# A transformer block on 8 cores: the last column chunk closes with 16 depth tiles, and the norm's Newton steps move to VectorE

### What is the reference?

```python
# --- layer 0 (seq_postln) ---
x = _layernorm(x + _L0_attn_ref(x, WQ, bQ, WK, bK, WV, bV, proj), axis=-1)
x = _layernorm(x + _L0_ffn_ref(x, gate_w, up_w, down_w, gate_scale, up_scale, down_scale), axis=-1)

def _L0_ffn_ref(x, gate_w, up_w, down_w, gate_scale, up_scale, down_scale):
    def _quantized_matmul(x, w, scale):
        wq = w.astype(jnp.float8_e4m3fn).astype(x.dtype)
        return jnp.einsum('bsi,io->bso', x, wq) * scale
    gate = jax.nn.silu(_quantized_matmul(x, gate_w, gate_scale))
    up = _quantized_matmul(x, up_w, up_scale)
    return _quantized_matmul(gate * up, down_w, down_scale)      # (tokens x 6144) @ (6144 x 2048)

def _layernorm(x, axis=-1, eps=1e-5):
    m = jnp.mean(x, axis=axis, keepdims=True)
    v = jnp.var(x, axis=axis, keepdims=True)
    return (x - m) / jnp.sqrt(v + eps)
```

### Which lines change?

The number of depth tiles in the closing part becomes one number for each column chunk (8, 8, 8, 16), so the outer part of the last column chunk has 32 depth tiles and its closing part 16. Since the closing part takes its tiles from those held in SBUF, the last column chunk starts at depth tile 16 and not at tile 8. The eight Newton computations of the second norm are issued by VectorE, right after the aggregation of the statistics; GpSimd has them no more. The first norm's stay on GpSimd.

```diff
-NCOUTER = 8
-D_ORDER = list(range(NCOUTER, IC)) + list(range(NCOUTER))
+NC = [8, 8, 8, 16]
+D_ORDER = [list(range(n, IC)) + list(range(n)) for n in NC]
+NI = [IC - n for n in NC]
+DT0 = [sum(NI[:q]) for q in range(4)]
...
-            for ix in range(NIOUT):
-                t, i = hq * IC + ix, D_ORDER[ix]
+            for ix in range(NI[hq]):
+                t, i = hq * IC + ix, D_ORDER[hq][ix]
...
-                for ix in range(NIOUT, IC):
+                for ix in range(NI[hq], IC):
...
+    def rstd_of(e, mv, out_rstd, out_nmr):
+        e.drain()
+        e.tensor_scalar(VE, mv[:, 1:2], EPS, None, ADD)
+        e.drain()
+        e.tensor_scalar(YR.bitcast(I32), VE.bitcast(I32), -0.5, RSQRT_MAGIC, MUL, ADD)
+        e.tensor_scalar(NH, VE, -0.5, None, MUL)
+        for _ in range(3):
+            e.drain()
+            e.tensor_scalar(TR, YR, YR, NH, MUL, MUL)
+            e.drain()
+            e.tensor_scalar(YR, TR, 1.5, YR, ADD, MUL)
+        e.drain()
+        e.tensor_copy(out_rstd, YR)
+        return e.tensor_scalar(out_nmr, mv[:, 0:1], YR, -1.0, MUL, MUL)
...
                 if hq == 3:
                     stats(3, c)
-                    need(e, s_ln2, c - 1)
                     e.drain()
-                    e.bn_aggr(MV[c % 2], BST2[:, c]).then_inc(s_mv2, 1)
+                    e.bn_aggr(MV[0], BST2[:, c])
+                    need(e, s_y, c - 1)
+                    rstd_of(e, MV[0], RSTD[c % 2], NMR[c % 2]).then_inc(s_ln2, 1)
...
-        for c in range(8):
-            e.wait_ge(s_mv2, c + 1)
-            rstd_of(MV[c % 2], c, s_ln2, s_y)
```

### Where does the old version spend its time?

The page is one execution under the profiler, slowest core; times in us unless marked ns, Lnnn a source line. Parts: engine busy times, 40 slices in busy tenths (PEclk is TensorE's granted clock), DMA queues, the critical chain, the costliest instruction groups (busy, mean ns, idle before and its releaser), DMA issues.

```text
span 2562.7 us, 30719 instructions; the slowest of 8 cores (2541.0 to 2562.7 us)
## 1 busy us (share of the span) xinstructions
PE 2419.3 (94%) x11056; PEld 1087.3 (42%) x11056; DVE 1562.1 (61%) x2078; ACT 226.0 (9%) x326; POOL 74.1 (3%) x226
## 2 busy tenths in 40 slices
PE   8999776589999999999999999999998999999996
PEld 3444332234444444444444444444443444444442
DVE  7765566327566566566566566556567494784852
ACT  3132032210000000000000000000000000000002
POOL 0000001110000000000000000000000000000003
PEclk9999887799999999999999999999999999999998
DMA  9877656652122112223222222222169356274463
GB/s 247 226 212 216 186 129 165 152 144 99 66 69 96 67 66 90 75 82 101 97 91 99 99 91 99 99 91 99 50 209 314 122 170 221 78 240 142 125 212 131
DMA packets 161877, 343.77 MB, mean 134 GB/s; under 512 B 71984, under 2 KB 72032, under 8 KB 145088
## 3 DMA queue, kind: packets, MB, share of 16 engines
q1 hardware_dynamic: 139168, 245.41, 32.4%
q10 hardware_dynamic: 17568, 68.69, 7.7%
q0 software_dynamic: 4992, 27.72, 3.3%
HBM read 290.91 MB, written 35.65 MB: 127 GB/s over the span
## 4 chain that ended last, share of the span: by engine, by line
PE 79%; DMA 7%; DVE 5%; issue 4%; POOLq 2%; ACT 1%; DVEq 1%; POOL 0%; SPq 0%; ACTq 0%
PE BANK L441 26%; PE BANK L440 26%; PE BANK L466 11%; PE BANK L467 11%; PE BANK L476 2%; PE BANK L477 2%; DMA STG<-wq 2%; DMA STG<-x_t 1%; DMA prj_sc<-PSPL 1%; DMA FR<-f_sc 1%; DMA STG<-prj 1%; PE BANK L399 1%; PE BANK L400 1%; POOLq L870 1%; DVEq L527 1%
## 5 line engine op out<-in xcount | busy, mean ns | idle before, releaser
L680 DVE SCALAR_TENSOR_TENSOR FF<-BANK,USC,SG 128x512 f32<-128x512 f32 x96 | 71.8, 748 | 487.6 <-PE BANK L441 487.6
L466 PE MATMUL BANK<-WD,FR 128*128 128x512 bf16 x896 | 339.6, 379 | 12.5 <-DMA FR<-f_sc 12.5
L467 PE MATMUL BANK<-WD,FR 128*128 128x512 bf16 x896 | 339.6, 379 | 0.0
L440 PE MATMUL BANK<-XT,GA 128*128 128x512 bf16 x768 | 291.1, 379 | 0.0
L441 PE MATMUL BANK<-XT,GA 128*128 128x512 bf16 x768 | 291.1, 379 | 0.0
L440 PE MATMUL BANK<-XT,UA 128*128 128x512 bf16 x768 | 291.1, 379 | 0.0
L441 PE MATMUL BANK<-XT,UA 128*128 128x512 bf16 x768 | 291.1, 379 | 0.0
L440 PE MATMUL BANK<-XT,GB 128*128 128x512 bf16 x768 | 291.1, 379 | 0.0
L441 PE MATMUL BANK<-XT,GB 128*128 128x512 bf16 x768 | 291.1, 379 | 0.0
L440 PE MATMUL BANK<-XT,UB 128*128 128x512 bf16 x768 | 291.1, 379 | 0.0
L441 PE MATMUL BANK<-XT,UB 128*128 128x512 bf16 x768 | 291.1, 379 | 0.0
(11 more groups left out here) (126 smaller groups left out, 2867.2 us busy)
## 6 DMA issues: line engine op xcount, KB each, us to landing
FR<-f_sc ACTq DMA_DIRECT2D x112, 512.0 KB, 4.6
RAW<-down SPq DMA_DIRECT2D x192, 256.0 KB, 3.9
WS<-gate SPq DMA_DIRECT2D x47, 1024.0 KB, 5.0
WS<-up SPq DMA_DIRECT2D x47, 1024.0 KB, 5.0
STG<-x_t SPq DMA_DIRECT2D x64, 256.0 KB, 5.6
STG<-wq SPq DMA_DIRECT2D x64, 256.0 KB, 5.0
STG<-prj SPq DMA_DIRECT2D x64, 256.0 KB, 4.6
f_sc<-FR SPq DMA_DIRECT2D x28, 512.0 KB, 2.6
```

The costliest lines, as they stand in the source:

```text
L440: e.matmul(bank[:], lw, XT[:, k0:k0 + 4, d * 128:d * 128 + 128], start=d == 0, stop=False)
L466: e.matmul(BANK[c][:], f[:, 0, cs], WD[t % NOUT][:], start=ix == 0, stop=False)
L467: mm = e.matmul(BANK[c][:], f[:, 1, cs], WD[t % NOUT][:], start=False, stop=False)
L680: e.scalar_tensor_tensor(ff[:], BANK[2 * (sq % 4) + 1][:], USC[:, ic:ic + 1], SG[sq % 2][:], MUL, MUL).then_inc(s_fu, 1)
```

### How fast was the old version?

| | before |
|---|---|
| time, median of 3 runs | 2574.18 us (2561.72 to 2575.39) |
| profiled execution, its own time | 2564.28 us |
| span of its slowest core (core 0) | 2562.7 us |
| spans of the other cores | 2541.0 to 2560.4 us |
| TensorE busy (share of span) | 2419.3 us (94%) |
| VectorE busy | 1562.1 us (61%) |
| ScalarE busy | 226.0 us (9%) |
| GpSimd busy | 74.1 us (3%) |
| chain that ended last | PE 79%, DMA 7%, DVE 5%, issue 4%, POOLq 2% |

### Did it help?

Faster: a run takes 0.51% less time than it did.

| | before | after |
|---|---|---|
| time, median of 21 runs each | 2563.37 us | 2551.62 us |
| ratio after / before | | 0.9949, 95% interval 0.9934 to 0.9965 |
| profiled execution: span of its slowest core | 2562.7 us (core 0) | 2545.7 us (core 7) |
| spans of all cores | 2541.0 to 2562.7 us | 2527.4 to 2545.7 us |
| TensorE busy | 2419.3 us | 2424.7 us |

The kernel became faster by 0.51% (0.35 to 0.66%). Of 2563.37 us that is 13.1 us, with an interval of 9 to 17. A few runs of either kernel, in which the cores of one die were slowed by some 40 to over 400 us, count in the medians but not in the ratio.

A forecast was written before the change was run, and what follows sets the result against it. TensorE bounds the kernel until the last column chunk closes, then a GpSimd queue sets the tail. 2539.4 + 2.6 + 2.5 + 0.3 + 5.2 ends the span at 2550.0, 12.7 us less; forecast 2560 us, range 2548 to 2568.

The forecast's parts named there:

- The queue and its removal: End of the last column chunk: GpSimd's 4.4 us chains can't keep a 3.45 us pace; VectorE's 5.1 us fits 6.9 us spacing.
- The sizes: Tail after the last bank: 2.6 us to aggregation's end, 2.5 Newton chain, 0.3 handover, 5.2 to the end; 12.7 us less.
- The single operation: Newton chain on VectorE: small operations take 0.154 us, gaps some 0.09; eleven or twelve make an estimated 2.5 us.
- Length of the final step: From the last normalisation to the end of the span: stays what it was, 5.2 us.
- No stall at the turn: Start of the longer closing part: its 16 weight tiles are needed rounded near 2484, last rounding before ended 2472.9; no stall.
- The other side: Last column chunk's 28 FR tiles load eight places earlier; 24 holding TensorE 1.1 us each add 27 us: 2588 us; slower 0.03.
- The absolute time: Whole kernel: 2560 us, 12.7 us off the median and a little more for two high runs of three; range 2548 to 2568.

### Why was the prediction right, and where its sizes were off?

The main cause: before the change the end of the kernel was set by a queue of eight Newton chains on GpSimd, which started 5.0 us apart in the mean (4.6 to 5.8), while banks came every 3.455 us. The tail, from the time at which the last bank was ready to the end, was 23.2 us; with the change it is 11.1. These rows of the kernel before (core 0) show the first of the chains, three later ones, and the eviction of the last bank, which had been ready at 2539.5:

```profile
2518.11 0.23 POOL L863 TENSOR_SCALAR SM<-SM 128x1 f32<-128x1 f32 x1 [1969.16 <-DVE SM L727]
...
2538.80 0.22 POOL L863 TENSOR_SCALAR SM<-SM 128x1 f32<-128x1 f32 x1 [0.36 <-POOL SM L874]
...
2543.61 0.63 DVE L719 TENSOR_TENSOR TMP<-BANK,DSCB 128x512 f32<-128x512 f32 x1
2543.65 0.22 POOL L863 TENSOR_SCALAR SM<-SM 128x1 f32<-128x1 f32 x1 [0.36 <-POOL SM L874]
...
2548.50 0.22 POOL L863 TENSOR_SCALAR SM<-SM 128x1 f32<-128x1 f32 x1 [0.36 <-POOL SM L874]
```

The eighth chain started at 2553.10. Seven steps of 5.0 - 3.455 us are 10.8 us of lag; with the 7.2 us that one token chunk needs by itself (2.6 on VectorE, 4.28 for the chain, 0.3 for the two handovers) that makes the 18.0 us from the last ready bank to the last normalisation.

Three runs show that this queue is the cause. With the longer closing part alone, the tail was 12.5 us and the ratio to the kernel before 0.9959 (0.9928 to 0.9989). With the Newton steps on VectorE alone it was 24.4 us and 0.9996 (0.9977 to 1.0014). With the old closing part and one Newton step in place of three on GpSimd, it was 11.2 us and 0.9967 (0.9931 to 1.0003); that interval reaches 1, so for this run the tail decides, which is 11.2 to 11.9 us on every core against 23.1 to 23.6 before.

- **The queue and its removal.** The prediction said that GpSimd could not keep the pace of the banks, that VectorE, at some 5.1 us a token chunk, could not either at 3.45, and that the spacing of 6.9 us is what keeps a queue from forming. The runs confirm each part. At a spacing of 3.455, with the closing part of 8 left as it was, VectorE took 5.33 us a token chunk without a pause; at 6.91 it waited 1.49 us for each bank.
- **What each half gives.** From the last ready bank to the last normalisation it was 18.0 us before (2539.5 to 2557.48), 7.3 with the closing part of 16 and the Newton steps on GpSimd (2531.50 to 2538.78), and 5.9 with both (2534.62 to 2540.49). The longer closing part is worth 10.7 us; VectorE's faster chain adds 1.4, and without it is worth nothing (a tail of 24.4 us against 23.2). The prediction gave only the sum.
- **The sizes.** The expected tail was 10.6 us, the measured one 11.1 to 11.7; the gain in it 12.7 against 12.1. Of the 0.5 us on the slowest core, 0.4 is a gap that nothing in the forecast had: 0.42 us ahead of the last token chunk's aggregation, so that VectorE took 2.97 us from the eviction to the end of the aggregation (2534.62 to 2537.59) and not 2.6. The gap is there on every core of the changed kernel and again (0.42 to 0.43) with Newton on VectorE and the closing of 8; its cause was not looked for. The Newton chain with its handover was priced at 2.5 + 0.3 us and took 2.90 (2537.59 to 2540.49), where two misses nearly cancel: the chain itself was mis-sized, 2.72 us and not 2.5, since the operations of the Newton loop last 0.27 and 0.21 us and not 0.154, and the handovers at its two ends took 0.18 and not 0.3.
- **The single operation.** The Trainium skill, "VectorE: DVE Perf Modes", section "The TRN2 errata", prices an f32 tensor_tensor of N elements at (N+151)/0.96 ns and says that many small tiles pay a fixed latency each time. At N = 512 that is 691 ns, and the trace has 0.69 us. Carried over to N = 1 and to another operation, tensor_scalar, it gives an estimate of 158 ns. The trace has 0.15 us for the small operations whose scalars are constants of the instruction, which agrees, and more for those that read scalars from SBUF: 0.27 with two of them and 0.21 with one, both in the Newton loop. There the measurement decides.
- **Length of the final step.** Normalisation and store of the last token chunk were to stay at 5.2 us. They did on the slowest core of the changed kernel (2540.49 to 2545.7); over its eight cores they took 5.2 to 5.9, and before 5.2 to 5.7. In the run with one Newton step on GpSimd, where token chunks end only 3.45 us apart, they took 5.9 to 6.6; why was not looked for.
- **No stall at the turn.** The prediction had the last weight tile rounded 11 us before the closing part begins. It was (2468.0 against 2479.09), and TensorE went on at 0.215 us a matmul across the turn.
- **The other side.** The FR loads of the last column chunk, which come eight places earlier, were to hold TensorE if anything did, for 27 us. TensorE's waits for FR were 12.5 us in all before (core 0) and 10.7 after (core 7), and 7.3 to 12.5 against 7.3 to 12.3 over the eight cores, so that price never fell due. From the first matmul of the down product on an FR tile to the last ready bank it took 634.0 us before and 634.8 after, in the mean of the cores: the new order neither gained nor lost there beyond 1 us.
- **The absolute time.** 2560 us was forecast and 2551.62 measured. It started from a median of three runs, 2574.18; over 21 runs the same kernel has 2563.37, 10.8 less. The forecast had taken only some 1.5 us off for two high runs. So the miss of 8 us is the starting point and not the change, whose size of 12.7 us lies in the measured interval of 9 to 17. From 2563.37 the same sum would have given 2550.7.

### What carries over to other kernels?

When several pieces finish one after another at the end of a kernel, compare two paces: how often the producer hands one over, and how long the slowest engine behind it needs for one. If the second is longer, the tail is one chain and, for every piece but the first, their difference. The pieces can be spaced by turning more of the producer's loop, so that it stays longer with each. That needs all inputs of that part at once and in time (here 16 rounded weight tiles in a ring of 20); where they are, the producer loses little (about 1 us of 634 here), and the spacing was worth 10.7 us of the 12.1. Moving the work to a faster engine that already has a share of each piece may only move the queue.

### What did the runs show of the hardware?

A 128x1 operation on VectorE takes 0.15 us where a tensor_tensor of 128x512 takes 0.69, so it is nearly all fixed cost. On VectorE a step of the Newton loop (two operations of 0.27 and 0.21 us and their gaps) takes 0.65 us in the changed kernel (2489.49 to 2490.14); on GpSimd, at 0.34 and 0.26 us with 0.17 us of issue ahead of each, it takes 0.95 in the kernel with only the longer closing part (2536.41 to 2537.36). The Trainium skill, "GPSIMD Engine Reference", section 3.1, puts GpSimd at about twice VectorE's time for a wide f32 add. No run here times such an add on GpSimd; for this chain of single elements the runs have 4.28 against 2.72 us.

GpSimd's small operations are held while VectorE adds two SBUF operands (ACC<-ACC,TMP). In the kernel before, on core 0:

```profile
2534.65 0.69 DVE L721 TENSOR_TENSOR ACC<-ACC,TMP 128x512 f32<-128x512 f32 x1
2534.97 0.59 POOL L869 TENSOR_SCALAR SM<-SM 128x1 f32<-128x1 f32 x1 [0.17 <-issue]
...
2536.16 0.34 POOL L869 TENSOR_SCALAR SM<-SM 128x1 f32<-128x1 f32 x1 [0.17 <-issue]
```

The same operation takes 0.34 us when it meets no such add. In the last column chunk of the eight cores before, 56 small GpSimd operations took over 0.4 us; each overlaps an add and ends 0.05 to 0.22 us after it. Another 32 overlap only the first 0.15 us of an add and are not drawn out. With the longer closing part alone no chain meets an add, and none is drawn out. This is part of why a queued chain took more than the 4.28 us of one alone.

The cores of one execution differ by more than the whole change is worth. In the kernel before, the eighth bank was ready between 2517.7 us (core 5) and 2539.5 us (core 0). TensorE's busy time and granted clock in the first 600 us were 508.1 us and 0.93 on core 5, 492.5 us and 0.91 on core 0. From 600 to 1880 us both were busy throughout at a granted clock of 1.00, the level of 2.4 GHz, and at the first matmul of the down product on an FR tile they were 18.7 of the 21.8 us apart. So most of the difference arose in the first 600 us. A change of 12 us is therefore read from the tail of each core and not from the spans.
